# An expert loop that begins with 48 full tiles while the last token group is still being dispatched, with twelve result buffers and an fp32 shared down product

## The chip, the cores and the metric

The kernel runs on one core of one Trainium2 chip. The metric is device time in microseconds (us), from a few runs of the same program; one further execution was taken with the hardware profiler, and all durations below come from it. Engines: PE (TensorE), DVE (VectorE), ACT (ScalarE), POOL (GpSimd), SP (SyncE, which here only issues DMAs). DMA engines move data between HBM and the on-chip buffer, issued from SP's queue or, where rows are scattered by an index, from POOL's.

## The reference

Cross attention on 32 x 64 tokens of width 256, then a mixture of 16 experts with 6 chosen per token and one shared expert, both with residual and a layer norm without parameters:

```python
def _L0_xattn_ref(hidden_states, memory_tokens, memory_mask):
    scores = einsum('bsd,bmd->bsm', hidden_states, memory_tokens) * scale
    attn = softmax(where(memory_mask, scores, -1e30))
    return einsum('bsm,bmd->bsd', attn, memory_tokens)      # 0 where no key is valid

def _L0_ffn_ref(x, gate_w, w1, w2, shared_w1, shared_w2):   # H, I, E, TOP_K = 256, 176, 16, 6
    shared_out = _silu_and_mul(xf @ shared_w1.T) @ shared_w2.T          # inner width 352
    probs = softmax(xf @ gate_w.T)
    routing_weights, selected = top_k(probs, TOP_K)
    combine = zeros((T, E)).at[arange(T)[:, None], selected].add(routing_weights)
    act = _silu_and_mul(einsum('th,eoh->teo', xf, w1))
    return einsum('te,tei,ehi->th', combine, act, w2) + shared_out

x = x + tanh(g_xattn[0]) * _L0_xattn_ref(_layernorm(x), ctx_2048, mask_BxS2_bk0)
x = x + tanh(g_ffn[0]) * _L0_ffn_ref(_layernorm(x), gate_w, w1, w2, shared_w1, shared_w2)
```

## The kernel before, in words

All is fp32. To get fp32 accuracy from the faster fp32r products, a product is split: both factors become a high part (an fp32r cast, by ACT) and a low part (the difference, by DVE), and `split_product` (L412) issues three matmuls, high x high, high x low and low x high.

**First stage, four groups of 512 tokens.** For each group: attention, the second norm (`norm_x2`), the normed rows turned (`transpose_x2n`) and split, router logits, the choice of 6 experts (`route`), the place of each row in its expert's list (`rank` on PE, `place` on DVE), the shared expert (`shared_up`, `shared_act`, `shared_down`). `dispatch` (POOL, L1128) then writes the group's rows to a DRAM array `slots`, in which every expert has a region of its own: 24 indirect DMAs a group (4 tiles of 128 rows x 6 choices, L1136), 96 in all. Between these, ACT and DVE split the weights of all experts: `high(m)`/`low(m)` for the first layer (W1h, W1l), `high2(q)`/`low2(q)` for a quarter of the second layer (W2h, W2l).

**Table.** After the last group is placed, `make_table` (DVE, L937) counts each expert's tiles of 128 rows and lists for 111 tile numbers the expert and the row at which the tile begins. PE turns the list into a row (L570), ACT stores it as integers (L764, `tile_table`). SP writes a tile of padding behind each expert's last row (L375).

**Second stage, the expert loop, 111 tiles.** `slot_tiles` runs a step for each tile, 12 steps a turn: the first turn written out, then a loop over turns, then a rest. Each engine reads the turn's 12 numbers into registers at the turn's start. In a step SP loads a tile of `slots` into one of 12 `tokens` buffers (L392); PE turns the rows of the next tile (L586), multiplies the tile with W1 (L600), turns the hidden part (L611) and multiplies an older tile with W2 (L624 to L628); ACT and DVE split and gate; ACT copies the result to one of 4 `y` buffers (L799); POOL adds it to one of three DRAM sums with an accumulating indirect DMA, the scatter (L1152). SP loads tile j into its buffer when the scatter of tile j - 12 has landed. `tokens` shares its memory with `rows`, out of which the dispatch reads, so SP waits for all 96 dispatches before the first load:

```python
            sp.wait_ge(table_read, 1)                                   # L380
            for k in range(2):
                sp.wait_ge(dispatched[k], NDISP * NGRP // 2)
            sp.wait_ge(pads_stored, 16 * (5 + E))
```

**End.** SP waits for the scatters, loads the three sums of each group (L400), DVE adds them, and SP stores the output (L405). What sets the order everywhere is the order of the code, engine by engine; semaphores tie the engines.

Of the kernel before, what the change touches and what calls it, by code (L numbers as in the profile page):

```python
# [19 lines left out]
Q2 = 4  # L20
SI = 352
# [7 lines left out]
RY = 4  # L29
# [8 lines left out]
PIECES = 3 + E  # L38
# [8 lines left out]
def sparse_block(nc, x, ctx_n, ctx_t, mask, gates, gate_w, w1, w1s, w2, w2s, consts, sel, out):  # L47
# [8 lines left out]
    with ExitStack() as stack:  # L56
# [23 lines left out]
        xTh2, xTl2 = sb("xTh", [P, 2, KC * GT], f32r), sb("xTl", [P, 2, KC * GT], f32r)  # L80
        xTh, xTl = xTh2[:, 0, :], xTl2[:, 0, :]
        y = sb("y", [P, G, D])
        chosen = sb("chosen", [P, 2, G, E], f16)
# [17 lines left out]
        sb("spacer", [P, D])  # L101
        sb("spacer_2", [P, D])
        x_in = sb("x_in", [P, 2, G, D])

        W1sh = sb("W1sh", [P, KC, 2 * SI], f32r)
        over = ExitStack()
        raw_shared = allocator(over)("raw_shared", [P, KC, 2 * SI])
        over.close()
        W1sl = sb("W1sl", [P, KC, 2 * SI], f32r)
# [15 lines left out]
        tile_of = sb("tile_of", [P, 6])  # L125
        W2sh = sb("W2sh", [P, SC, D], f32r)
        over = ExitStack()
        raw2_shared = allocator(over)("raw2_shared", [P, SC * D])
        over.close()
        W2sl = sb("W2sl", [P, SC, D], f32r)  # L130
        act_s = sb("act_s", [P, 2, GT])
        hsh, hsl = sb("hsh", [P, SC, GT], f32r), sb("hsl", [P, SC, GT], f32r)
# [27 lines left out]
        def logit_ps(g):  # L160
# [8 lines left out]
        table_ps = bank[0:1, 2, 0:2 * P].rearrange("p (q n) -> p q n", q=2)  # L169
# [6 lines left out]
        piece_in = [sem(f"piece_in_{m}") for m in range(PIECES)]  # L176
        raw2_in = [sem(f"raw2_in_{h}") for h in range(2)]
# [25 lines left out]
        s_up_done, s_tanh_made, s_act_made, s_high_made, s_low_made = (  # L203
            sem("s_up_done"), sem("s_tanh_made"), sem("s_act_made"), sem("s_high_made"), sem("s_low_made"))
# [5 lines left out]
        scattered = [sem(f"scattered_{k}") for k in range(RY)]  # L210
# [17 lines left out]
        def slot_tiles(eng, step, turn=None, drain=DRAIN):  # L228
# [7 lines left out]
            with eng.Fori(1, end) as i:  # L236
                regs = turn(i)
                for k in range(U):
                    step(i * U + k, k, i, regs)
            regs = turn(end)  # L240
            for k in range(ST - end * U + drain):
                step(end * U + k, k, end, regs)

        turns_made = [0]

        def turn_values(eng, i, before, row, most):
# [962 lines left out]
```

## Time and profile before

| | us |
|---|---|
| median of 3 runs | 466.56 (465.1 to 467.38) |
| the profiled execution's own time | 464.73 |
| its span, first to last instruction | 462.5 |
| mean granted TensorE clock, as a share of full speed | 0.873 |
| busy in the span: PE, DVE, POOL, ACT | 349.8, 318.2, 276.9, 207.8 |

The profiled execution lies 2.23 us above its span and 1.83 us below the median. A stretch is best read in the page's picture of 40 slices (11.6 us each): the first stage fills the slices up to about 160 us, the expert loop those from about 188 to 431 us, the end the last three.

### The profile page before, as it was taken

Reading aid. Unit: us, or ns where it says so; the run is one execution under the profiler, and the core shown is the slowest. Engines: PE = TensorE matmul, PEld = TensorE weight load, DVE = VectorE, ACT = ScalarE, POOL = GpSimd, SP = SyncE. Lnnn points to the kernel's source line nnn. Section 1 sums busy time; section 2 is a strip of 40 time slices with the busy share of each in tenths; the row PEclk is TensorE's granted clock in tenths of the full one; section 3 lists DMA queues with packets and bytes.
Section 4 is the critical chain, followed back from the end, with each engine's and each line's share of the span. In section 5 each row is a group of like instructions: output and inputs, shape, how many; then the busy total and the mean of one; then the engine's idle time right before and its main releaser. Section 6 shows DMA issues by size and latency. Waiting matters only on the chain.

```text
span 462.5 us, 9343 instructions
## 1 busy us (share of the span) xinstructions
PE 349.8 (76%) x2239; PEld 322.3 (70%) x2240; DVE 318.2 (69%) x1010; ACT 207.8 (45%) x580; POOL 276.9 (60%) x211
## 2 busy tenths in 40 slices
PE   1869759789697600899989899898989899898100
PEld 1657658587584500798989899898989899897000
DVE  4875996887848740487868878787878778786044
ACT  1541426346314610365656556565656566565000
POOL 0000777777777885086767767676768767676300
PEclk9985968959857865799999999999999999999655
DMA  7589357954899822567887878687787878775698
GB/s 242 178 271 371 140 177 258 289 196 151 165 263 346 290 97 97 155 102 128 135 137 120 142 119 137 114 142 131 119 147 124 132 122 137 120 118 59 125 347 298
DMA packets 66202, 80.26 MB, mean 174 GB/s; under 512 B 6786, under 2 KB 60164, under 8 KB 66182
## 3 DMA queue, kind: packets, MB, share of 16 engines
q1 hardware_dynamic: 45590, 51.30, 37.1%
q0 software_dynamic: 20592, 28.72, 36.6%
q8 instruction: 9, 0.15, 0.1%
q14 instruction: 11, 0.09, 0.1%
HBM read 40.00 MB, written 39.99 MB: 173 GB/s over the span
## 4 chain that ended last, share of the span: by engine, by line
PE 56%; POOL 14%; issue 12%; DVE 8%; DMA 4%; SPq 3%; ACT 2%; POOLq 1%; DVEq 0%; ACTq 0%
POOL slots L1136 14%; PE bank L414 9%; PE bank L416 9%; PE bank L415 9%; PE bank L586 6%; PE bank L624 3%; PE bank L627 3%; PE bank L628 3%; PE bank L625 3%; PE bank L626 3%; SPq L400 3%; PE bank L611 3%; PE bank L612 3%; DMA part<-sum_z 2%; PE bank L470 2%
## 5 line engine op out<-in xcount | busy, mean ns | idle before, releaser
L1136 POOL DMA_INDIRECT slots<-rows,place_ids x96 | 105.6, 1100 | 75.7 <-issue 75.4
L414 PE MATMUL bank<-W1h,xTh 128*128 x222 | 82.0, 369 | 0.6 <-DVE xTl L1087 0.6
L1152 POOL DMA_INDIRECT sum_x<-y,tokens x37 | 57.1, 1542 | 32.9 <-DMA sum_y<-y,tokens 15.2
L1152 POOL DMA_INDIRECT sum_y<-y,tokens x37 | 57.0, 1542 | 29.9 <-ACT y L799 18.0
L586 PE MATMUL bank<-const,tokens 128*128 128x128 f32 x222 | 43.4, 278 | 38.1 <-DMA tokens<-slots 26.9
L416 PE MATMUL bank<-W1h,xTl 128*128 x222 | 72.2, 325 | 0.0
L415 PE MATMUL bank<-W1l,xTh 128*128 x222 | 71.9, 324 | 0.0
L1087 DVE TENSOR_TENSOR xTl<-bank,xTh 128x256 fp32r<-128x256 f32 x111 | 47.1, 425 | 34.2 <-ACT xTh L779 31.2
L1152 POOL DMA_INDIRECT sum_z<-y,tokens x37 | 57.0, 1541 | 17.1 <-DMA sum_x<-y,tokens 11.2
L788 ACT ACTIVATE gated<-bank 128x176 f32<-128x176 f32 x111 | 35.3, 318 | 61.9 <-PE bank L416 61.9
L779 ACT CAST xTh<-bank 128x256 fp32r<-128x256 f32 x111 | 41.9, 378 | 35.0 <-PE bank L586 34.8
L586 PEld LDWEIGHTS bank<-const,tokens 128*128 128x128 f32 x222 | 27.3, 143 | 40.2 <-DMA tokens<-slots 27.3
L1098 DVE SCALAR_TENSOR_TENSOR gated<-gated,bank 128x176 f32<-128x176 f32 x111 | 37.5, 338 | 25.7 <-ACT gated L788 25.4
L1101 DVE SCALAR_TENSOR_TENSOR hidden<-gated,tokens,bank 128x176 f32<-128x176 f32 x111 | 44.1, 397 | 16.1 <-DVE gated L1098 0.2
L799 ACT COPY y<-bank 128x256 f32<-128x256 f32 x111 | 41.5, 374 | 29.1 <-PE bank L628 29.1
L414 PEld LDWEIGHTS bank<-W1h,xTh 128*128 128x128 f32 x222 | 42.3, 190 | 2.5 <-issue 1.0
L415 PEld LDWEIGHTS bank<-W1l,xTh 128*128 128x128 f32 x222 | 42.6, 192 | 0.0
L416 PEld LDWEIGHTS bank<-W1h,xTl 128*128 128x128 f32 x222 | 42.2, 190 | 0.0
L792 ACT CAST hTh<-bank 128x256 fp32r<-128x256 f32 x111 | 41.5, 374 | 0.5 <-PE bank L612 0.4
L624 PE MATMUL bank<-W2h,hTh 112*128 x111 | 40.6, 366 | 0.5 <-DVE hTh L1109 0.5
L1109 DVE TENSOR_TENSOR hTh<-bank,hTh 64x128 fp32r<-64x128 f32 x111 | 32.5, 293 | 1.5
L1107 DVE TENSOR_TENSOR hTl<-bank,hTh 112x128 fp32r<-112x128 f32 x111 | 31.4, 283 | 0.4 <-ACT hTh L792 0.4
(151 smaller groups left out, 840.4 us busy)
## 6 DMA issues: line engine op xcount, KB each, us to landing
tokens<-slots SPq DMA_DIRECT2D x111, 144.0 KB, 2.5
raw<-in_w SPq DMA_DIRECT2D x16, 352.0 KB, 5.4
slots<-pad_rows SPq DMA_DIRECT2D x17, 144.0 KB, 6.1
x_in<-in_x SPq DMA_DIRECT2D x4, 512.0 KB, 6.0
ctxT_in<-in_ctx_t SPq DMA_DIRECT2D x4, 512.0 KB, 5.0
ctx_in<-in_ctx_n SPq DMA_DIRECT2D x4, 512.0 KB, 4.1
sum_x<-x_in SPq DMA_DIRECT2D x4, 512.0 KB, 3.6
sum_z<-pad_rows SPq DMA_DIRECT2D x1, 2048.0 KB, 9.9
```

Of the source, the lines that this page charges most:

```text
L414: nc.tensor.matmul(dst, lh, rh, start=start, stop=False)
L415: nc.tensor.matmul(dst, lh, rl, start=False, stop=False)
L416: return nc.tensor.matmul(dst, ll, rh, start=False, stop=stop)
L586: end = nc.tensor.transpose(gT_ps[:, k1 % 2, c * P:(c + 1) * P], tokens[:, k1, c * P:(c + 1) * P], identity)
L624: nc.tensor.matmul(dst, h, of_expert(W2h, KA, 0), start=True, stop=False)
L779: nc.scalar.copy(xTh[:, (k1 % 2) * 2 * P:(k1 % 2 + 1) * 2 * P], gT_ps[:, k1 % 2, 0:2 * P]).then_inc(c_xTh_made, 1)
L792: nc.scalar.copy(hTh[:, (k - 1) % 2, :, :], hT_ps[:, (k - 1) % 2, 0:IC * P].rearrange("p (c n) -> p c n", c=IC)).then_inc(c_hTh_made, 1)
L799: nc.scalar.copy(y[:, k2, :], y_ps[:, k % 2, 0:D]).then_inc(c_y_made, 1)
L1087: nc.vector.tensor_tensor(xTl[:, at], gT_ps[:, k1 % 2, 0:2 * P], xTh[:, at].bitcast(f32), ALU.subtract).then_inc(c_xTl_made, 1)
L1101: nc.vector.scalar_tensor_tensor(out=hidden[:, k % 2, :], in0=g, scalar=tokens[:, k, bass.ds(e + D, 1)], in1=gu_ps[:, k % 2, I:2 * I], op0 ...
L1136: nc.gpsimd.indirect_dma_start(out=slots, out_offset=bass.IndirectOffsetOnAxis(ap=place_ids[:, g % 2, t, r:r + 1], axis=0), in_=rows[:, g ...
L1152: nc.gpsimd.indirect_dma_start(out=sums[k % 3], out_offset=bass.IndirectOffsetOnAxis(ap=token_ids[:, k, IDC:IDC + 1], axis=0), in_=y[:, k ...
```

## The change

The loop's tiles are taken from two tables. `early_table` lists up to 48 tiles that are full after three groups; `late_table` lists, after the last group, what those left over, 111 numbers in all as before. SP begins to load after the dispatch of the third group, writes the paddings after the first 12 loads, and waits for the last dispatch and the paddings ahead of the fifth turn only. `rows` is cut in two so that the fourth group's rows (`rows_1`) lie apart from `tokens`. There are twelve result buffers, eight of them over `xTh_1` and `xTl_1`; a scatter waits for the one three tiles before it, as before. The shared expert's down product takes one fp32 matmul for three split ones, without its casts and differences and without a split of its weights. The second-layer splits go in the order 2, 0, 1, 3, two of them ahead of the table. The sums and the output are moved with four consecutive rows in a partition, where they had rows 128 apart. The diff, cut:

```diff
-RY = 4
+EARLY = 48
+Q2_ORDER = (2, 0, 1, 3)
...
-        rows = allocator(over)("rows", [P, 2, G, ROW])
+        tokens = allocator(over)("tokens", [P, U, ROW])
         over.close()
-        tokens = sb("tokens", [P, U, ROW])
+        rows = [sb("rows_0", [P, G, ROW])]
+        sb("tokens_rest", [P, U - G, ROW])
+        rows.append(sb("rows_1", [P, G, ROW]))
...
-            sp.wait_ge(pad_at_made, 1)
...
-            store_shared(3, 0)
-            store_shared(3, 1)
             sp.wait_ge(table_read, 1)
-            for k in range(2):
-                sp.wait_ge(dispatched[k], NDISP * NGRP // 2)
-            sp.wait_ge(pads_stored, 16 * (5 + E))
+            sp.wait_ge(dispatched[0], NDISP * 2)
+            sp.wait_ge(dispatched[1], NDISP)
...
-                    sp.wait_ge(scattered[k % RY], (i * (U // RY) + k // RY - U // RY + 1) * 16)
+                    sp.wait_ge(scattered[k], i * 16)
                 sp.dma_start(tokens[:, k, :], slots[bass.ds(at[k], P), :]).then_inc(loaded[k], 16)
+                if static and j == U - 1:
+                    store_shared(3, 0)
+                    store_shared(3, 1)
+                    store_pads()
...
+            def all_rows_placed():
+                sp.wait_ge(dispatched[1], NDISP * 2)
+                sp.wait_ge(pads_stored, 16 * (5 + E))
+            slot_tiles(sp, step, lambda i: turn_values(sp, i, 0, 1, E * CAP), before_late=all_rows_placed)
...
-                                 sums[a][g * GT:(g + 1) * GT, :].rearrange("(t p) d -> p t d", p=P)
+                                 sums[a][g * GT:(g + 1) * GT, :].rearrange("(p t) d -> p t d", p=P)
...
-                    end = split_product(outs_ps[h][:, t, :], hsh[0:r, c1, tok], hsl[0:r, c1, tok],
-                                        W2sh[0:r, c1, :], W2sl[0:r, c1, :], c1 == 0, c1 == SC - 1)
+                    end = nc.tensor.matmul(outs_ps[h][:, t, :], hid_s[0:r, c1, tok], W2s[0:r, c1, :],
+                                           start=c1 == 0, stop=c1 == SC - 1)
...
             shared_tanh(n, 0)
-            for m in range(14, 17):
-                high(m)
-            shared_high(n, 0)
+            high(16)
+            high(17)
             shared_tanh(n, 1)
...
+            high2(0)
             shared_tanh(n, 2)
-            shared_high(n, 2)
+            act.wait_ge(x2_stored, 16 * NGRP)
+            high2(1)
             act.wait_ge(table_turned, 1)
-            nc.scalar.copy(tile_table[:, :, :], table_ps[:, :, 0:SW]).then_inc(table_read, 1)
+            nc.scalar.copy(tile_table[:, :, 0:EARLY], table_ps[:, 0:2, 0:EARLY])
+            nc.scalar.copy(tile_table[:, :, EARLY:SW], table_ps[:, 2:4, 0:SW - EARLY]).then_inc(table_read, 1)
+            high2(2)
             shared_out(n, 0)
             shared_out(n, 1)
+            high2(3)
...
-                    wait(act, scattered[k2], (i * (U // RY) + (k - 2) // RY) * 16)
-                    nc.scalar.copy(y[:, k2, :], y_ps[:, k % 2, 0:D]).then_inc(c_y_made, 1)
+                    nc.scalar.copy(y_row((k - 2) % U), y_ps[:, k % 2, 0:D]).then_inc(c_y_made, 1)
...
             route(n)
-            low(13)
+            early_table()
             place(n)
-            make_table()
             shared_act(n, 0)
...
+            late_table()
+            low(15)
...
-                wait(pool, scattered[(k - 3) % RY], (i * (U // RY) + (k - 3) // RY + 1) * 16)
+                wait(pool, scattered[(k - 3) % U], (i + (k - 3) // U + 1) * 16)
```

`early_table` and `late_table` are made of the same small DVE operations as `make_table` (a count, a comparison, a sum, a prefix sum in four steps, two reductions); the late one takes the tiles already used out of each expert's count and adds them to its first row.

The order of SP's queue around the first loads, before (L310 is the shared result of group 3, L372 reads where the paddings go, L251 reads the turn's numbers):

```order
L304 DMA sum_x<-x_in 128x4x256
L310 DMA sum_y<-y 128x2x256 x2
L372 TENSOR_LOAD pad_at
L375 ISA
L375 DMA slots<-pad_rows 128x288
```

and now (L264 reads the turn's numbers, L395 loads a tile):

```order
L313 DMA sum_x<-x_in 128x4x256
L319 DMA sum_y<-y 128x2x256 x2
L264 TENSOR_LOAD tile_table
L395 ISA
L395 DMA tokens<-slots 128x288
```

The first loads stand where the paddings stood; the paddings and the last shared results follow behind the twelfth load.

ACT at the end of the first stage, before (L686 is the shared expert's tanh, L694 its cast, L703 W1's, L709 and L710 a quarter of W2's, L764 the table, L699 the shared result):

```order
L694 CAST hsh<-act_s 128x512
L686 ACTIVATE act_s<-bank 96x512
L694 CAST hsh<-act_s 96x512
L764 CAST tile_table<-bank 1x240
L709 CAST W2h<-raw 112x4x256
L710 CAST W2h<-raw 128x4x256
L709 CAST W2h<-raw 112x4x256
L710 CAST W2h<-raw 128x4x256
L699 COPY y<-bank 128x512 x2
L709 CAST W2h<-raw 112x4x256
```

and now (L707 tanh, L724 and L725 a quarter of W2, L773 and L774 the two tables, L713 the shared result, L786 the loop's first step):

```order
L725 CAST W2h<-raw 128x4x256
L707 ACTIVATE hid_s<-bank 96x512
L724 CAST W2h<-raw 112x4x256
L725 CAST W2h<-raw 128x4x256
L773 CAST tile_table<-bank 1x2x48
L774 CAST tile_table<-bank 1x2x72
L724 CAST W2h<-raw 112x4x256
L725 CAST W2h<-raw 128x4x256
L713 COPY y<-bank 128x512 x2
L724 CAST W2h<-raw 112x4x256
L725 CAST W2h<-raw 128x4x256
L786 CAST xTh<-bank 128x256 x2
```

Two quarters of W2 come ahead of the table, one behind it, and only the last stands between the shared result and the loop.

DVE after the last group's routing now (L923 is the end of `route`, L952 to L975 `early_table`, L931 the start of `place`); in the kernel before, one W1 difference (L980) stood in this gap and the whole table behind `place`:

```order
L970 TENSOR_REDUCE tile_of<-wide 128x1
L971 TENSOR_REDUCE tile_of<-wide 128x1
L972 SCALAR_TENSOR_TENSOR used<-used,full 128x16
L974 TENSOR_SCALAR tile_of<-tile_of 128x1
L975 TENSOR_SCALAR tile_of<-tile_of,rows_before 128x1
L931 TENSOR_TENSOR wide<-bank,base 128x64
L933 TENSOR_TENSOR base<-bank,base 128x16
L934 TENSOR_TENSOR wide<-wide,chosen 128x64
L936 MAX places<-wide 128x8 x4
L938 TENSOR_SCALAR place_ids<-places 128x4x6
L1003 SCALAR_TENSOR_TENSOR hid_s<-hid_s,bank 128x512
```

The early table stands ahead of `place`, and the shared expert's first gating (L1003) no longer has a table ahead of it.

## Rows read from the trace of the kernel before

**Rows 1.** The page's 40 slices: busy tenths of PE and of POOL
```profile
PE   1869759789697600899989899898989899898100
...
POOL 0000777777777885086767767676768767676300
```

**Rows 2.** Waits: engine line <- releaser: us in total, times, longest; second row SP's queue
```profile
PE bank L586 <- DMA tokens<-slots: 26.9, 1, 26.9
...
SPq L382 <- DMA slots<-rows,place_ids: 22.6, 1, 22.6
```

**Rows 3.** Timeline of POOL, the dispatches (start us, us, line, idle before)
```profile
47.17 1.15 POOL L1136 DMA_INDIRECT slots<-rows,place_ids  x1 [46.74 <-issue]
...
141.35 0.97 POOL L1136 DMA_INDIRECT slots<-rows,place_ids  x1 [0.30 <-issue]
...
154.80 6.44 POOL L1136 DMA_INDIRECT slots<-rows,place_ids  x1 [0.30 <-issue]
...
180.77 0.98 POOL L1136 DMA_INDIRECT slots<-rows,place_ids  x1 [0.30 <-issue]
```

**Rows 4.** Timeline of DVE, ACT and PE from the last group's place to the loop
```profile
139.18 0.22 DVE L926 TENSOR_TENSOR wide<-bank,base 128x64 f32<-128x64 f32 x1 [3.22 <-PE bank L484]
...
140.22 0.18 DVE L933 TENSOR_SCALAR place_ids<-places 128x24 uint32<-128x24 f32 x1
...
143.70 0.68 DVE L967 SCALAR_TENSOR_TENSOR act_s<-act_s,bank 128x512 f32<-128x512 f32 x1
...
153.40 0.34 ACT L764 CAST tile_table<-bank 1x240 int32<-1x240 f32 x1
...
155.77 4.62 DVE L987 TENSOR_TENSOR W2l<-raw,W2h 112x1024 fp32r<-112x1024 f32 x4
...
159.67 0.59 ACT L699 COPY y<-bank 128x512 f32<-128x512 f32 x1 [1.66 <-PE bank L416]
...
162.18 4.63 DVE L987 TENSOR_TENSOR W2l<-raw,W2h 112x1024 fp32r<-112x1024 f32 x4 [1.79 <-ACT W2h L710]
162.99 1.04 ACT L710 CAST W2h<-raw 128x1024 fp32r<-128x1024 f32 x1
...
188.34 0.66 PE L414 MATMUL bank<-W1h,xTh 128*128 x1 [0.58 <-DVE xTl L1087]
```

**Rows 5.** Chain that ended last (start us, us, what): the first load, two turn starts
```profile
184.33 2.20 DMA tokens<-slots
213.18 1.12 issue
238.82 1.47 issue
```

**Rows 6.** Timeline of POOL in the loop: a run of scatters (start us, us)
```profile
232.88 1.54 POOL L1152 DMA_INDIRECT sum_z<-y,tokens  x1 [1.28 <-DMA sum_x<-y,tokens]
...
238.42 1.54 POOL L1152 DMA_INDIRECT sum_z<-y,tokens  x1 [0.30 <-issue]
```

**Rows 7.** Timeline of PE in the first stage: fp32 readout, split down product and their successors
```profile
99.45 0.56 PE L414 MATMUL bank<-W2sh,hsh 96*128 96x256 f32 x1
...
103.30 0.40 PE L414 MATMUL bank<-xTh,W1sh 128*128 128x512 f32 x1
...
115.31 1.89 PE L454 MATMUL bank<-ctx_in,probsT 128*128 128x256 f32 x8
116.84 0.58 PE L414 MATMUL bank<-xTh,W1sh 128*96 128x512 f32 x1
```

**Rows 8.** Chain at the end: the last scatter, the last load of sums
```profile
431.25 3.77 DMA sum_z<-y,tokens
...
447.93 8.73 DMA part<-sum_z
```

**Rows 9.** Busy time by stretch: stretch, its length, PE, PEld, DVE, ACT, POOL, clock, DMA share, GB/s
```profile
12.00:14.00 2.00, 0.85 (x3) 0.77 (x4) 1.85 (x9) 1.00 (x1) 0.00 (x0) 1.00 1.03 401
...
440.00:452.00 12.00, 0.00 (x0) 0.00 (x0) 4.90 (x4) 0.00 (x0) 0.00 (x0) 0.50 1.08 350
```

More of the change, by code:

```diff
@@ L209, in sparse_block @@
         loaded = [sem(f"loaded_{k}") for k in range(U)]
[L210 removed]
+        scattered = [sem(f"scattered_{k}") for k in range(U)]
         c_xT_done, c_xTh_made, c_xTl_made = sem("c_xT_done"), sem("c_xTh_made"), sem("c_xTl_made")
@@ L235, in slot_tiles @@
             end = ST // U
[L236 to L239, printed above, removed]
+            for a, b in (((1, EARLY // U), (EARLY // U, end)) if before_late else ((1, end),)):
+                with eng.Fori(a, b) as i:
+                    regs = turn(i)
+                    for k in range(U):
+                        step(i * U + k, k, i, regs)
+                if b < end:
+                    before_late()
             regs = turn(end)
@@ L346, in _ @@
             load_x(2)
-            for m in range(9, 13):
+            for m in range(8, 12):
                 load_piece(m)
@@ L568, in _ @@
             pe.wait_ge(table_made, 1)
-            for q in range(2):
+            for q in range(4):
                 end = nc.tensor.matmul(table_ps[:, q, :], tile_of[:, 4 + q:5 + q], identity, start=True, stop=True)
@@ L657, in norm_x2 @@
                 for t in (2, 3):
-                    end = nc.scalar.activation(rows[:, g % 2, t, 0:D], x_tile(g, t), ACT.Identity,
+                    end = nc.scalar.activation(rows[g % 2][:, t, 0:D], x_tile(g, t), ACT.Identity,
                                                bias=shift2[:, t:t + 1], scale=newton[:, 1, 7, t:t + 1])
@@ L724, in _ @@
             high(3)
-            high(4)
             norm_x2(0)
@@ L734, in _ @@
                 shared_tanh(n, 0)
-                for m in range(5 + 3 * n, 8 + 3 * n):
+                for m in range(4 + 4 * n, 8 + 4 * n):
                     high(m)
-                shared_high(n, 0)
                 exp_scores(n + 1)
@@ L1008, in _ @@
             make_bias(slice(G, T))
-            nc.vector.memset(rows[:, :, :, IDC:ROW], 0.0)
+            for of_group in rows:
+                nc.vector.memset(of_group[:, :, IDC:ROW], 0.0)
+            nc.vector.memset(used[:, E:E + 1], 0.0)
             chained(nc.vector.memset(pad_rows[:, :], 0.0))
@@ L1042, in _ @@
                 score_max(n + 1)
-                shared_low(n, 0)
-                if n == 0:
-                    low(4)
-                low(3 * n + 5)
-                low(3 * n + 6)
+                for m in range(4 * n + 4, 4 * n + 7):
+                    low(m)
                 shared_act(n, 1)
-                shared_low(n, 1)
                 attend(n + 1)
```

226 lines of the change are left out of this document (113 added, 113 removed).

## Prediction

> **What bounds the kernel now.** I read the picture of slices first [rows 1]: PE is near full from slice 16 to 36, and empty in the two slices before, while POOL works on without a gap. Then the waits [rows 2]: PE's longest wait for one thing is 26.9 us for the first loaded tile, and SP's longest is 22.6 us for dispatches. Then POOL's own order [rows 3]: the first dispatch starts at 47.17, the 73rd, which is the first of the last group, at 141.35, the last at 180.77, each 1.28 us after the one before where nothing disturbs it; POOL ends at 181.75. The first load leaves at 184.33 and takes 2.20 us [rows 5], the first expert product starts at 188.34 [rows 4]. So there are three stretches in a row: a first stage that ends with POOL's queue, the loop, and an end of 31 us. Inside the loop PE is the limit: from one turn's start to the next 25.64 us pass [rows 5], 1.47 of them a pause in which PE reads its numbers, the other 24.17 twelve tiles at 2.01 us. POOL keeps up with that: left alone, it issues three scatters in 238.42 - 232.88 = 5.54 us, 1.85 us each [rows 6].
>
> **The start of the loop.** The change lets the first 48 tiles go before the last 24 dispatches are done. What is late in place of them? Four things, taken in turn.
> *The table.* It was stored at 153.40 to 153.74 [rows 4]. The early table fits in DVE's wait for the ranks, 3.22 us, where one difference of W1 leaves: `make_table` cost 143.70 - 140.40 = 3.3 us [rows 4], the early one has about as many small operations, so I price it at 3.5 us, hidden but for 0 to 1 us. The late one, some 4 us by the same scale, stands behind the first gating, so PE gets that gating 3.3 us earlier and waits a little for the table instead. I leave the table at 150 to 155; with 2.2 us of load the tiles are there by 157, ahead of the rest.
> *The shared result.* PE may start the loop's products only after the copy that ended at 159.67 + 0.59 = 160.26 [rows 4]. Its chain loses the casts and differences and gains a late table ahead of the last gating; I keep 160.3, with bounds of 157 and 163.
> *The second-layer weights.* DVE's last differences ended at 166.81 [rows 4], hidden today under POOL. Three quarters now come ahead of the shared result; the fourth is cast behind it (two casts of 1.04) and its difference costs half of 4.63: 160.3 + 2.0 + 2.3 = 164.6.
> *The loop's own first steps* stand behind these on ACT and DVE: one split of rows, about half a microsecond. So the first product starts at about **165.2**, 23.1 us earlier, with bounds of 162 and 168.
>
> **Twelve tiles, then POOL.** The scatters still stand behind all dispatches on POOL's queue. Loop tiles 0 to 11 need no scatter: there are twelve token buffers and now twelve result buffers. Tile 12 is loaded when the scatter of tile 0 has landed, 3.77 us after it starts by the last scatter [rows 8], and 2.2 us later it is there: POOL's end + 0.3 + 3.8 + 2.2. Where does POOL end? The dispatches are the same 96 and stay back to back if each group is placed in time; place and dispatch are now nearly tied (placed at 140.40, dispatched at 141.35 [rows 3, 4]). The fp32 down product shifts placing a little. Six pieces of it stand between logits and the next ranks: 103.30 - 99.45 = 3.85 us, 0.64 a piece at PE's low clock [rows 7]. Four fp32 products of the same shape took 116.84 - 115.31 = 1.53 us, 0.38 each at the high clock, so 0.38 to 0.77 a piece: from 1.6 us less to 0.8 us more per group, and less does not help, since POOL has no earlier gap. Over three groups 0 to 2.4 us; I take 1. DVE differences hold POOL up (the dispatch at 154.80 took 6.44 us, through the 4.62 us of differences [rows 3, 4]); all of W2's remain, two of W1's and the three hidden ones leave, worth up to 1 us. POOL ends at 182.5 (181 to 184), and tile 12 can be turned at 188.8. PE wants it at 165.2 + 22.8 = 188.0: the first turn lasts 213.18 - 188.34 = 24.84 us, and the turning of tile 12 comes one tile of 2.01 us before its end. So the two ends meet, and tile 12 is turned at about **189**, where before it was 211.2: **22 us** gained, with bounds of 20 and 24. This is also the most that twelve buffers allow while POOL's end stays, so an earlier start would bring nothing.
> After that POOL is behind by some three tiles, and catches up: 12 x 1.85 = 22.2 us a turn against PE's 25.64. PE then goes on at its pace, and the last scatter comes 22 us earlier too. The twelve result buffers have no price and no gain of their own beyond that: ACT's copies wait for PE alone today.
>
> **The end.** After the last scatter lands, 435.02, twelve loads and four stores of 512 KB follow, until 462.5; the last load lands at 447.93 + 8.73 = 456.66 [rows 8]. Rows of a partition change from four runs of 1 KB to one of 4 KB. With 1 KB runs 350 GB/s were moved while the queues were full; a stretch of loads of W1, whose runs are 2.75 KB, reached 401 GB/s [rows 9]. By then twelve loads and three stores, 7.9 MB, take 19.7 us in place of 22.5: **3 us** less, bounds 0 and 5.
>
> The Trainium skill speaks against this term: "DMA: Bandwidth & Descriptors", Specifications, puts HBM at about 358 GB/s for a core, and full rate at runs of 512 bytes or more. By that the end is at its limit already and the term is 0. The 401 GB/s [rows 9] do not agree with such a limit, so I keep the 3 us.
>
> **The rest** costs nothing: fewer casts on ACT and differences on DVE in the first stage are hidden under POOL's queue, and if that cover went the three removed pairs would still be savings; SP's paddings move behind the twelfth load, where SP waits for scatters until about 187 anyway.
>
> **The sum.** Span 462.5 - 22 - 3 = 437.5; with the 2.23 us outside it 439.7, against 464.73 for the profiled execution. That execution lies 1.83 us under the median of the three runs; the new median should lie between 439.7 and 441.5. I say **441**.
>
> **The rivals.**
> *The end stays at 350 GB/s.* Then the twelve loads and three stores take 22.5 us as now, and the time is 444. For it: the rate is flat for 12 us. Against it: the 401 GB/s. Chance 0.2. The skill's limit named above is the reason for its size.
> *POOL does not catch up.* If a scatter in a backlog cost 2.13 us, its mean spacing in the loop, in place of 1.85, the 111 scatters behind 182.5 would end at 182.5 + 111 x 2.13 + 3.8 = 423 in place of 435: 12 us gained, with the end's 3 us a time of 451. Against it: three scatters in 5.54 us. Chance 0.08.
> *The start is late.* If the loaded W2 or the table hold the first product until 171, tile 12 comes at 194, 17 us gained, 446. Nothing in the trace waits for W2's loads, but ACT now asks for them 8 us earlier. Chance 0.1.
> *The change does not take effect*, because some wait still ties the first tile to the last dispatch: only the end's 3 us, 463. I find no such wait. Chance 0.03.
> *Slower: fp32 products hold PE at its low clock in the first stage.* If PE's clock stayed at 1.2 GHz there, the twelve down pieces of a group would take 0.77 us each, where three split products take half of 0.64 at the high clock: 12 x 0.45 = 5.4 us. The 36 shared up products have 512 columns where those have 256, so 0.43 us each in place of 0.21: 7.7 more. Beyond some 6 us a group (four groups against 25 us of gain) the change loses; at the full 13 us it would give up to 441 + 52 = 493, less what runs at the low clock already. Against it: the fp32 readout ran at the high clock in the middle of the stage [rows 7]. Chance 0.04.
>
> **How the numbers follow.** The forecast has 0.55: its own bounds are 436 (24 and 5 gained) to 445. The range takes in the late start and the flat end and half of POOL's case: 435 to 450. What stays outside is the slow case, the case without effect and the tails. A measurement of this kernel can tell some 0.5%, 2.3 us, from no change. Faster by more than that: 0.93, all but the last two rivals; slower 0.04; within it 0.03.
>
> **What would show it.** Right: the first load at 150 to 156 and the first product near 165; a dispatch on POOL beside PE's products until about 182; one wait of PE of 0 to 3 us for a load at the end of the first turn and none later; scatters 1.85 us apart for about forty tiles from 182; turns of 25.6 us; above 380 GB/s at the end. Wrong: a first load after 160, PE waiting for loads in the second and third turn, a gap on POOL before the last group's dispatch of more than 3 us, or a rate of 350 GB/s at the end.

## The result, and the profile after

The changed kernel takes 444.59 us (median of 4 runs, 441.84 to 445.8) against 465.83 us (4 runs, 464.53 to 467.38): a ratio of 0.9535, 95% interval 0.9478 to 0.9591. That is faster, inside the forecast range of 435 to 450, and 3.6 us above the forecast of 441. The execution that was profiled was the longest of the four, 445.8 us with a span of 444.0; a second profile of the same kernel, among the experiments, has a span of 439.1 and the time 440.89. Both are read here, since they differ where the forecast was short.

The page's slices of the changed kernel, busy tenths of PE and POOL, answer to [rows 1]; the two empty slices of PE are gone, and POOL works on beside a busy PE:

```profile
PE   1898778978959749979989898999989899998100
...
POOL 0000477677777797787788776675867677676400
```

Its waits (engine, line, releaser: us in total, times, longest), to be held against the 26.9 us of [rows 2]:

```profile
PE bank L607 <- DMA tokens<-slots: 3.2, 1, 3.2
```

Its timeline from the last group's place to the second turn (start us, us, engine, line; in brackets the idle time before), which answers to [rows 3, 4]:

```profile
49.18 1.15 POOL L1157 DMA_INDIRECT slots<-rows,place_ids  x1 [48.75 <-issue]
83.07 0.97 POOL L1157 DMA_INDIRECT slots<-rows,place_ids  x1 [2.53 <-DVE place_ids L938]
147.32 0.97 POOL L1157 DMA_INDIRECT slots<-rows,place_ids  x1 [0.92 <-DVE place_ids L938]
152.17 1.04 ACT L724 CAST W2h<-raw 112x1024 fp32r<-112x1024 f32 x1 [3.78 <-DMA raw<-in_w]
156.67 0.22 ACT L773 CAST tile_table<-bank 1x96 int32<-1x96 f32 x1
156.87 7.88 POOL L1157 DMA_INDIRECT slots<-rows,place_ids  x1 [0.31 <-issue]
157.01 6.89 DVE L1018 TENSOR_TENSOR W2l<-raw,W2h 112x1024 fp32r<-112x1024 f32 x6
167.22 0.66 PE L434 MATMUL bank<-W1h,xTh 128*128 x1 [5.05 <-DVE xTl L1108]
...
185.70 0.98 POOL L1157 DMA_INDIRECT slots<-rows,place_ids  x1 [0.30 <-issue]
193.66 0.69 PE L607 MATMUL bank<-const,tokens 128*128 128x128 f32 x2 [3.17 <-DMA tokens<-slots]
...
252.76 1.54 POOL L1173 DMA_INDIRECT sum_y<-y,tokens  x1 [1.86 <-ACT y L806]
```

The first product starts at 167.22 in place of 188.34. Tile 12 is turned at 193.66, 17.5 us earlier than the 211.2 of before, and that is the only wait of PE for a load. POOL, which is behind by then, issues scatters 1.85 us apart until about 250.9 and then waits for results again: it has caught up.

The second profile of the same kernel, the same places:

```profile
47.23 1.15 POOL L1157 DMA_INDIRECT slots<-rows,place_ids  x1 [46.81 <-issue]
165.31 0.66 PE L434 MATMUL bank<-W1h,xTh 128*128 x1 [5.04 <-DVE xTl L1108]
181.21 0.97 POOL L1157 DMA_INDIRECT slots<-rows,place_ids  x1 [0.30 <-issue]
189.88 0.44 PE L607 MATMUL bank<-const,tokens 128*128 128x128 f32 x2 [1.44 <-DMA tokens<-slots]
```

Here the first dispatch starts where it did before [rows 3], 47.2, and the last ends at 182.2 where the first profile has 186.7. PE waits 1.44 us for tile 12 and 0.78 us for the tile behind it.

The end, as the chain of waits has it, in the first profile and then in the second (start us, us, what), against [rows 8]:

```profile
415.14 3.78 DMA sum_z<-y_over_xTh,tokens
...
425.00 13.42 DMA part<-sum_z
```

```profile
411.00 3.79 DMA sum_z<-y_over_xTh,tokens
...
420.98 12.52 DMA part<-sum_z
```

From the landing of the last scatter to the end of the span 25.1 and 24.3 us pass, where it was 27.5.

### The profile page after: what moved, and what is told of

The parts are those of the page before. It is cut to its first block, busy times and chain, and to the rows that moved or that the text cites. A ratio compares the mean times of both kernels' runs of the same rounds, so it can differ in the third digit from the quotient of the medians.

```text
span 444.0 us, 9109 instructions
## 1 busy us (share of the span) xinstructions
PE 358.5 (81%) x2195; PEld 326.0 (73%) x2196; DVE 314.7 (71%) x1021; ACT 200.7 (45%) x568; POOL 276.9 (62%) x211
## 4 chain that ended last, share of the span: by engine, by line
PE 64%; DMA 10%; SPq 8%; DVE 8%; issue 5%; POOL 2%; ACT 2%; POOLq 0%; DVEq 0%
PE bank L434 9%; PE bank L436 9%; PE bank L435 9%; PE bank L607 5%; DMA sum_x<-x_in 4%; SPq L330 4%; DMA part<-sum_z 3%; PE bank L647 3%; PE bank L650 3%; PE bank L648 3%; PE bank L651 3%; PE bank L649 3%; PE bank L634 2%; PE bank L635 2%; PE bank L490 2%
## 5 line engine op out<-in xcount | busy, mean ns | idle before, releaser
L786 ACT CAST xTh<-bank 128x256 fp32r<-128x256 f32 x111 | 41.8, 378 | 14.8 <-PE bank L607 14.7
L607 PEld LDWEIGHTS bank<-const,tokens 128*128 128x128 f32 x222 | 27.5, 143 | 15.8 <-issue 12.3
L1173 POOL DMA_INDIRECT sum_x<-y_over_xTh,tokens x19 | 29.3, 1543 | 8.2 <-DMA sum_y<-y,tokens 3.4
L1173 POOL DMA_INDIRECT sum_z<-y,tokens x18 | 27.7, 1541 | 7.8 <-issue 4.7
L1173 POOL DMA_INDIRECT sum_y<-y_over_xTl,tokens x18 | 27.7, 1541 | 7.1 <-issue 2.5
L539 PE MATMUL bank<-W2s,hid_s 128*128 128x256 f32 (+1 forms) x96 | 29.7, 470 | 2.8 <-DVE hid_s L1005 2.8
```

Of the source, the lines that this page charges most:

```text
L607: end = nc.tensor.transpose(gT_ps[:, k1 % 2, c * P:(c + 1) * P], tokens[:, k1, c * P:(c + 1) * P], identity)
L786: nc.scalar.copy(xTh[:, (k1 % 2) * 2 * P:(k1 % 2 + 1) * 2 * P], gT_ps[:, k1 % 2, 0:2 * P]).then_inc(c_xTh_made, 1)
L1173: nc.gpsimd.indirect_dma_start(out=sums[k % 3], out_offset=bass.IndirectOffsetOnAxis(ap=token_ids[:, k, IDC:IDC + 1], axis=0), in_=y_row(k ...
```

## The experiments

In each the edit is against the changed kernel, where nothing else is said. Ratios are to the kernel before, timed on the same chip. The changed kernel's own 444.68 us and 0.9542 are from one chip; several of the experiments ran on others, and for these the ratio is the better comparison.

### The same kernel again

> The changed kernel once more, nothing edited. Its first trace has the first dispatch at 49.18 us where the kernel before has it at 47.17, and the readout of the first group at 3.78 us where it was 1.99. Theory A (the program itself sets PE's clock there): the readout again takes about 3.8 us, the first dispatch starts at 49 to 49.4, the last ends at 186 to 187.5, and the time is 444 to 446. Theory B (an accident of one execution): the readout takes 2.0 to 3.8, the first dispatch starts anywhere from 47 to 49.4, the last ends 183 to 187.5, and the time goes with it, 441 to 446.

444.68 us (6 runs, 440.89 to 447.34), ratio 0.9542 (0.9492 to 0.9592). The profiled execution was the shortest, 440.89. The first readout took 3.21 us, the first dispatch started at 47.23 and the last ended at 182.2: theory B. The first stage is not the same in two executions of one program.

Where POOL's late end in the first profile comes from can be read group by group, against the kernel before. The first profile's PE (start us, us, line):

```profile
23.65 3.78 PE L474 MATMUL bank<-ctx_in,probsT 128*128 128x256 f32 x8 [0.68 <-ACT probsT L693]
54.24 3.19 PE L474 MATMUL bank<-ctx_in,probsT 128*128 128x256 f32 x8
64.39 1.97 PE L482 MATMUL bank<-const,rows 128*128 128x128 f32 x8 [2.98 <-DVE rows L856]
71.26 5.47 PE L539 MATMUL bank<-W2s,hid_s 96*128 96x256 f32 x12
76.16 0.99 PE L434 MATMUL bank<-xTh,W1sh 128*128 128x512 f32 x1
```

and the same places of the kernel before (these rows were not shown above):

```profile
23.32 1.99 PE L454 MATMUL bank<-ctx_in,probsT 128*128 128x256 f32 x8 [0.73 <-ACT probsT L671]
51.89 1.89 PE L454 MATMUL bank<-ctx_in,probsT 128*128 128x256 f32 x8
61.21 1.21 PE L462 MATMUL bank<-const,rows 128*128 128x128 f32 x8 [3.90 <-DVE rows L851]
67.42 0.56 PE L414 MATMUL bank<-W2sh,hsh 96*128 96x256 f32 x1
71.41 0.63 PE L414 MATMUL bank<-xTh,W1sh 128*128 128x512 f32 x1
```

The readout of the first group takes 1.8 us more, and the first place is 2.0 us later. In the second group the readout takes 1.3 us more, the turning of the rows 0.8, and the six pieces of the down product 76.16 - 71.26 = 4.90 where 18 split products took 71.41 - 67.42 = 3.99, so 0.9: together 3.0, and the second place is 3.05 us further behind. The third and fourth group add 0.7 and 0.1, although their six pieces take 0.3 and 0.9 us more than the split products did. So of the 5.8 us by which the last group is placed later in this execution, about 2.1 are the down products; the rest is work that the change did not touch, at a slower pace: the first readout takes nearly twice its time.

### Rows 128 apart at the end again

```diff
-                                 sums[a][g * GT:(g + 1) * GT, :].rearrange("(p t) d -> p t d", p=P)
+                                 sums[a][g * GT:(g + 1) * GT, :].rearrange("(t p) d -> p t d", p=P)
```

(and the same for the output)

> The changed kernel with its sums and its output moved as before, rows 128 apart in a partition (runs of 1 KB in place of 4 KB); everything up to the last scatter is the same. Theory A (long runs bring the rate at the end): 350 GB/s again in place of 396 to 405, and 2 to 3 us slower than the changed kernel. Theory B (the end is at the limit of the memory anyway, the rate has another reason): the same time within 0.5 us.

447.93 us (6 runs), ratio 0.9624 (0.9577 to 0.9671), 3.25 us over the changed kernel's median on the same chip; the two intervals overlap a little, so the trace decides. Busy time by stretch at the end (stretch, length, PE, PEld, DVE, ACT, POOL, granted clock, DMA share, GB/s), this kernel and then the changed one, second profile:

```profile
419.00:433.00 14.00, 0.00 (x0) 0.00 (x0) 7.35 (x6) 0.00 (x0) 0.00 (x0) 0.50 1.08 349
```

```profile
421.00:434.00 13.00, 0.00 (x0) 0.00 (x0) 7.82 (x7) 0.00 (x0) 0.00 (x0) 0.50 1.02 403
```

349 GB/s with runs of 1 KB, as before [rows 9], and 403 with 4 KB. From the last landing, at 413.01, the end takes 27.4 us in place of 24.3. Theory A, and the prediction's 3 us. The Trainium skill, "DMA: Bandwidth & Descriptors", Specifications, has about 358 GB/s for a core; 403 does not agree. The Trainium skill, "HBM Reference", Specifications (TRN2), says that a core that streams alone measures well above that share, about 425; the one core at work here reached 403, above the share and short of 425.

### Six dispatches among the scatters

```diff
+                        if g < NGRP - 1 or t < G - 1:
+                            dispatch_row(g, t, r)
...
                     compute_op=ALU.add).then_inc(scattered[k], 16)
+                if static and j < U and j % 2 == 1:
+                    dispatch_row(NGRP - 1, G - 1, j // 2)
```

> The changed kernel with the last six of the 96 dispatches moved on POOL's queue: one behind every second scatter of the first turn. POOL does the same work, but its first scatter starts about 7.7 us earlier, at 179. Theory A (the end of the dispatches sets when tile 12 can be loaded, and PE waits for that and nothing else): PE's wait of 3.17 us for the load of tile 12 goes, everything behind it is 3 us earlier, 3 us faster than the changed kernel, POOL catches up by about 255. Theory B (from PE's first product on PE's pace sets the end, or POOL's backlog is hidden): no change within 0.5 us. Theory C (POOL falls behind, since the six cost 1.28 us each among the scatters): PE waits in the second turn in place of the first, no change or up to 3 us slower.

443.79 us (6 runs, 438.27 to 445.66), ratio 0.9436 (0.9366 to 0.9506), against 444.68 us and 0.9542 (0.9492 to 0.9592) for the changed kernel: by the medians 1 us less, by the ratios 5 (this one counts the three shortest of the six runs), with intervals that overlap. The time settles nothing. The trace (POOL and PE) does:

```profile
166.30 0.66 PE L434 MATMUL bank<-W1h,xTh 128*128 x1 [5.05 <-DVE xTl L1108]
175.82 1.57 POOL L1177 DMA_INDIRECT sum_x<-y_over_xTh,tokens  x1 [0.30 <-issue]
192.96 0.41 PE L607 MATMUL bank<-const,tokens 128*128 128x128 f32 x2 [1.55 <-issue]
```

The first scatter starts at 175.82, and PE has no wait for a load left; the row at 192.96 is the first of the second turn and waits only for PE's own numbers. Of theory A the wait and its cause hold, but its 3 us are not shown: PE's first product, at 166.30, is the limit now, and from there the second turn begins no earlier than in the second profile above, whose first product came at 165.31. Two limits lay within 3 us of each other.

### All 96 dispatches before the first load

```diff
-            sp.wait_ge(dispatched[1], NDISP)
+            sp.wait_ge(dispatched[1], NDISP * 2)
```

> The changed kernel with one number undone: SP waits for all 96 dispatches before the first load, as in the kernel before, where the changed one waits for 72. Table, buffers, fp32 product and end are as changed. Theory A (the early loads bring nearly the whole gain): first load at 188, first product at about 192.5, 4 us later than in the kernel before since POOL ends 5 us later, no wait at tile 12; the gain of about 17 us at the last scatter becomes a loss of 4, and with the end's 2.4 us the time is 465 to 468, that of the kernel before or 2 us more. Theory B (buffers or the removed casts bring a part by themselves): 450 to 460.

463.6 us (10 runs), ratio 0.9969 (0.9933 to 1.0006): the kernel before, within 0.7%, with a first product at 188.59 and a last dispatch that ends at 181.9. PE waits for the first tile as it did before [rows 2]:

```profile
186.79 1.47 PE L607 MATMUL bank<-const,tokens 128*128 128x128 f32 x4 [27.25 <-DMA tokens<-slots]
```

What is left of the gain, 1.5 us by the medians (465.15 for the kernel before), is no more than the end's part. Theory A: the early loads carry the rest. It lies 1.4 us under the expected 465; in the execution that was profiled POOL ended as in the kernel before and not 5 us later.

### One fp32r product for the shared down product

```diff
-                    end = nc.tensor.matmul(outs_ps[h][:, t, :], hid_s[0:r, c1, tok], W2s[0:r, c1, :],
+                    end = nc.tensor.matmul(outs_ps[h][:, t, :], hid_s[0:r, c1, tok], W2sh[0:r, c1, :],
```

> The changed kernel with its shared down product as one fp32r matmul of the high parts (W2's shared weights and the hidden part rounded to fp32r, the low parts left out): PE time for these pieces falls to about a quarter, and ACT and DVE get nothing more than one cast of 128x768. In the traces of the changed kernel six fp32 pieces between the logits and the ranks took 4.2 to 5.3 us at PE's low clock, and ten at the end of the first stage 4.6 to 6.1 us. Theory A (the fp32 product is what makes the changed kernel's median 4 us longer than forecast, by late places and a late shared result): no gap on POOL before the second and third group, last dispatch done by 181.5, first product by 162, PE's wait for tile 12 remains about 3 us, and the time is 2 to 4 us less, with less spread. Theory B (the fp32 product is paid by slack, PE's clock before it decides): place up to 3 us earlier in a group but POOL ends as in the undisturbed trace, 182, and the median changes by less than 1 us.

443.44 us (6 runs), ratio 0.9496 (0.9454 to 0.9538). By the medians about 1 us less than the changed kernel, by the ratios 2, with intervals that overlap; theory A had 2 to 4, so the time does not decide between the two. The trace (PE and POOL):

```profile
23.66 3.78 PE L477 MATMUL bank<-ctx_in,probsT 128*128 128x256 f32 x8 [0.68 <-ACT probsT L696]
48.54 1.15 POOL L1163 DMA_INDIRECT slots<-rows,place_ids  x1 [48.12 <-issue]
162.00 0.66 PE L437 MATMUL bank<-W1h,xTh 128*128 x1 [4.56 <-DVE xTl L1114]
183.00 0.97 POOL L1163 DMA_INDIRECT slots<-rows,place_ids  x1 [0.30 <-issue]
190.84 0.69 PE L610 MATMUL bank<-const,tokens 128*128 128x128 f32 x2 [6.06 <-DMA tokens<-slots]
```

The slow readout is there with cheap down products too, so these do not cause it. The first product comes at 162.00, 5.2 us before the first profile's. Of this PE gives 2.4 back by tile 12, where it waits 6.06 us in place of 3.17; the other 2.8 us, by which tile 12 is turned earlier, follow POOL's end, which came 2.7 earlier. So the earlier start itself brings nothing at tile 12, as the prediction said.

### The fp32 down product in the kernel before

The edit is against the kernel before; the casts and differences of the hidden part go too.

```diff
-                    end = split_product(outs_ps[h][:, t, :], hsh[0:r, c1, tok], hsl[0:r, c1, tok],
-                                        W2sh[0:r, c1, :], W2sl[0:r, c1, :], c1 == 0, c1 == SC - 1)
+                    end = nc.tensor.matmul(outs_ps[h][:, t, :], hid_s[0:r, c1, tok], W2s[0:r, c1, :],
+                                           start=c1 == 0, stop=c1 == SC - 1)
```

> The kernel before with this one part of the change: the shared down product as one fp32 matmul, without the casts and differences of the hidden part. There the end of POOL's dispatches sets the start of the loop one to one. Theory A (0.9 us more per group at PE's low clock, as 4.90 us for six fp32 pieces stand against 3.99 us for 18 split ones, mostly in POOL's slack): the last dispatch 0 to 2 us later, the time 0 to 2 us longer. Theory B (the fp32 product makes the first stage longer by 4 us or more): the time 4 us longer. Theory C (the three removed pairs of casts and differences weigh more): up to 1 us faster.

467.51 us (12 runs) against 466.55 (17), ratio 1.0028 (0.9998 to 1.0058): 0 to 2.7 us longer, 1.3 by the ratio, which is not clear of zero. That is theory A's size; theory B is out, and theory C all but out. In this trace the last dispatch ends at 181.5, as before, so the added time is not to be seen in the one execution that was profiled.

### The last tanh ahead of the weights' casts

Six dispatches among the scatters, and besides:

```diff
-            high2(0)
             shared_tanh(n, 2)
+            high2(0)
```

> The run with six dispatches among the scatters, and besides ACT's last tanh of the shared expert ahead of the first quarter of the second-layer weights, which waited 3.8 to 5.8 us for its load and held that tanh. Theory A (with POOL's end out of the way PE's first product sets the end, and it hangs on that tanh): shared result 2 to 3 us earlier, first product at about 163.5 where it was 166.3, no wait of PE for tile 12, 2 to 3 us less than with the dispatches moved alone, 4 less than the changed kernel. Theory B (the weights' own load and casts set the first product): within 0.5 us of the run with the dispatches moved alone.

439.48 us (6 runs, 437.44 to 441.88), ratio 0.9424 (0.9381 to 0.9467), below the changed kernel's interval. First product at 162.42, first scatter at 174.50, and the second turn begins at 188.80 in place of 192.9:

```profile
162.42 0.65 PE L434 MATMUL bank<-W1h,xTh 128*128 x1 [4.30 <-DVE xTl L1108]
174.50 1.57 POOL L1177 DMA_INDIRECT sum_x<-y_over_xTh,tokens  x1 [0.31 <-issue]
188.80 0.41 PE L607 MATMUL bank<-const,tokens 128*128 128x128 f32 x2 [1.19 <-issue]
```

Theory A. The changed kernel's first quarter of W2 waits for its load, 3.8 us in the first profile, ahead of the last tanh on ACT's queue, and so holds the shared result and PE's first product. By the traces that costs 4 us here, where POOL's end is out of the way: 192.96 becomes 188.80. The times alone do not show it, since against the run with six dispatches moved the medians give 4.3 us and the ratios 0.6, and the tanh was not moved alone.

### Four result buffers

```diff
-            return y_rings[k // G][:, k % G, :]
+            return y[:, k % G, :]
...
+                    wait(act, scattered[(k - 6) % U], (i + (k - 6) // U + 1) * 16)
```

> The changed kernel with four result buffers in place of twelve, as the kernel before has: the copy of tile 4's result waits for the scatter of tile 0. Theory A (twelve result buffers are what lets PE run twelve tiles ahead of POOL): PE stops at about its ninth tile, near 182, until the first scatter has landed at 186, and tile 12 is turned at about 195 in place of 190; 4 to 6 us slower than the changed kernel. Theory B (the token buffers alone set the limit, result buffers have no price): no change within 0.5 us.

449.6 us (6 runs), ratio 0.964 (0.9601 to 0.968): 5 us slower, theory A. ACT's copies and PE's second turn:

```profile
185.53 0.37 ACT L807 COPY y<-bank 128x256 f32<-128x256 f32 x1 [8.56 <-DMA sum_x<-y,tokens]
...
198.25 0.41 PE L607 MATMUL bank<-const,tokens 128*128 128x128 f32 x2 [1.29 <-issue]
```

The fifth copy waits 8.56 us for the first scatter, and the second turn begins at 198.25 in place of 192.9.

### No differences of the second layer's weights on DVE

```diff
                 nc.scalar.copy(W2h[:, at, 1, :], raw2[:, at, 1, :]).then_inc(high2_made, 1)
+                nc.scalar.copy(W2l[0:KA, at, 0, :], raw2[0:KA, at, 0, :])
+                nc.scalar.copy(W2l[:, at, 1, :], raw2[:, at, 1, :]).then_inc(low2_made, 1)
...
-            for q in range(E // Q2):
-                low2(q)
```

> The changed kernel with the differences of the second-layer weights left out on DVE: ACT casts the raw weights into the low part's place instead, eight more casts of 1.05 us, so the low parts are wrong and the loop starts some 8 us later. What is looked at is POOL alone: with the differences one dispatch took 7.4 to 7.9 us and a later one 2.4 to 2.8, where others take 0.97. Theory A (a difference of two operands in the on-chip buffer on DVE holds a dispatch on POOL until it is done): no dispatch of the last group takes over 2 us, and the last starts 8 us earlier, at 173 to 174 if the first starts at 47. Theory B (the two long dispatches are slow for another reason, such as the loads of the weights or the queue being full): one still takes over 6 us, POOL ends at 182.

The time, 444.82 us in the one run, says nothing here, since the kernel leaves out the differences and has eight more casts. POOL in the last group:

```profile
155.91 0.97 POOL L1157 DMA_INDIRECT slots<-rows,place_ids  x1 [0.30 <-issue]
...
176.35 0.97 POOL L1157 DMA_INDIRECT slots<-rows,place_ids  x1 [0.30 <-issue]
```

No dispatch of the last group takes over 1.5 us. The last group begins at 146.37 and ends at 177.32, 30.95 us; in the first profile of the changed kernel it ran from 147.32 to 186.68, 39.36. The differences cost POOL 8.4 of their 9.25 us: theory A. (The expected 173 to 174 was for a first dispatch at 47; this execution had the slow readout, 3.78 us.) The Trainium skill, "SBUF — State Buffer", SBUF: two separate sides, says that a DVE operation with two inputs there and a GpSimd operation that reads there shut each other out for a whole instruction. By that rule a dispatch and a difference should not overlap; the trace agrees in that one dispatch takes 7.88 us beside six differences of 6.89 us in all, and ends only behind them.

### Dummy products in PE's waits

```diff
+            def dummies(g, n):
+                at = bank[:, 2 if g else 6, 2 * P:3 * P]
+                for _ in range(n):
+                    nc.tensor.matmul(at, identity, const[:, C_IDENT:C_IDENT + P], start=True, stop=True)
```

> The changed kernel with dummy products added on PE where it waits in the first stage: 12 of 128x128x128 in fp32 ahead of the first transposes, 10 a group ahead of the turning of the normed rows, 5 a group ahead of the logits, into unused bank columns. They add work and change no result. Theory A (PE's clock in the first stage decides when the groups are placed, and this, through POOL's end, is what spreads the changed kernel over 441 to 447 us): the readout of the first group takes 2.0 us, the six fp32 pieces 2.3 to 3 us in place of 4.2 to 5.3, the first dispatch starts by 45, POOL ends by 181, and the time is 2 to 4 us less, with less spread. Theory B (the clock does not follow what PE does there, or the first stage hangs on DVE, ACT and loads): first dispatch at 47 to 49 or later, no change, or slower by the 2 to 3 us that the added products may take.

439.78 us (6 runs, 437.27 to 441.77), ratio 0.9433 (0.9403 to 0.9464), 5 us less than the changed kernel where 2 to 4 were expected, for work that computes nothing. PE and POOL:

```profile
23.10 3.78 PE L479 MATMUL bank<-ctx_in,probsT 128*128 128x256 f32 x8 [0.67 <-ACT probsT L702]
36.46 0.40 PE L498 MATMUL bank<-gate_parts_r,xTh 128*128 128x32 f32 x2 [0.53 <-DVE xTl L903]
45.42 1.15 POOL L1166 DMA_INDIRECT slots<-rows,place_ids  x1 [45.00 <-issue]
94.98 2.84 PE L547 MATMUL bank<-W2s,hid_s 96*128 96x256 f32 x12
179.21 0.98 POOL L1166 DMA_INDIRECT slots<-rows,place_ids  x1 [0.30 <-issue]
186.99 0.69 PE L616 MATMUL bank<-const,tokens 128*128 128x128 f32 x2 [4.33 <-DMA tokens<-slots]
```

A pair of logit products takes 0.40 where it took 0.61, the third group's six down pieces 2.84 where they took 4.5 to 5.5 (the second group's still 4.5); the dispatches start at 45.42 and end at 180.2, without a gap between groups. One part of theory A was wrong: the first readout still took 3.78 us. And the runs still lie 4.5 us apart, where they lay 6.4 apart, so PE's pace in the first stage is not shown to be all of the spread.

### The three together, with six and with twelve dispatches moved

The first has the edits of the last three sections that made it faster: six dispatches among the scatters, the tanh first, the dummies. In the second the dispatches of two tiles of rows stand behind every third scatter of the first three turns, which are written out on POOL:

```diff
+                        if g < NGRP - 1 or t < G - 2:
...
+                if static and j < 3 * U and j % 3 == 2:
+                    dispatch_row(NGRP - 1, G - 2 + j // (TOPK * 3), j // 3 % TOPK)
```

> Three edits together on the changed kernel: six dispatches among the first turn's scatters, the last tanh ahead of the weights' casts, and the dummy products of the first stage. Theory A (the three act on three different limits, POOL's end, PE's start and the first stage's clock, and add up until POOL's total work is the limit): first product at about 158, first scatter at 173, PE waits up to 4 us for loads in the second turn since POOL is behind, median 434 to 437. Theory B (POOL's total of dispatches and scatters is the limit already): the same 439.5 to 440 that the second and third edit gave.

> The same, with twelve dispatches moved, one behind every third scatter of the first three turns. POOL's work is the same but lies where it has slack: 12 scatters and 4 dispatches are 27.3 us a turn against PE's 25.7, with a start some 8 us earlier. Theory A: first scatter at 165 to 169, no wait of PE for loads in the first three turns, the last scatter lands some 10 us earlier than in the changed kernel, median 431 to 434. Theory B (scatters and dispatches in turn cost more than alone, or the pads and shared results hold the first scatter): as the kernel with six, or longer.

431.8 us (6 runs), ratio 0.9273 (0.9238 to 0.9308), and 428.68 us (7 runs), ratio 0.9194 (0.9155 to 0.9233): both faster than expected, 3 to 4% below the changed kernel. In the first the second turn begins at 182.96 and PE waits for no load after those of the first two tiles, so the expected wait of up to 4 us did not come. Of the second no trace is read here.

## Why the prediction was right, point by point

**The gain's place: right.** One number on SP's queue carries it (463.6 us with it undone), the load of tile 12 after POOL's end limits it in both profiles, and POOL catches up. By the second profile the sum's steps stand as follows: first product 165.2 forecast, 165.31 measured; POOL's end 182.5 and 182.2; tile 12 turned at 189 and 189.9; span 437.5 and 439.1; time 439.7 and 440.89. From POOL's end to the turning of tile 12, 6.3 us were summed; 7.7 and 7.0 passed in the second and the first profile.

**POOL's end: the step that failed in the first profile.** The place of the groups was priced at 1 us, with bounds of 0 and 2.4, from the fp32 pieces at either pace of PE. The pieces' own price was about right (in the first profile 0.9, 0.3 and 0.9 us in three groups, against a bound of 0.8 each; in the kernel before 0 to 2.7 us by the experiment). But the last place was 1.7 us later in the second profile and 5.8 in the first, since the same slow pace takes the readout and the turning of rows as well, and place and dispatch were tied, as the prediction said: nothing absorbs it. POOL ended at 186.7, outside 181 to 184, and tile 12 came at 193.7, in place of 189 (187 to 191 by the bounds of 20 and 24 us gained). The rival of the late start has nearly these numbers, tile 12 at 194 and a time of 446, but not this path: the first product came at 167.22, inside its bounds of 162 to 168, and PE then waited for POOL's end. The measured time lies in the range because this was wide enough for a term that was too small.

**From one execution to the median: also mis-sized.** The step "the new median should lie between 439.7 and 441.5" took the profiled execution of before as typical, which it was for that kernel (464.73, a median of 465.83). Ten executions of the changed kernel lie between 440.89 and 447.34, with a median of 444.68, and the one that matches the sum is the shortest. In the two that have a trace, 4.5 us at POOL's end became 4.1 us at the last scatter's landing and 4.9 of span; for the other eight this is not shown. The traces of the experiments fit it, without proving it: where the first readout took 1.99 us, six kernels, the profiled execution was among the shorter half of its kernel's runs each time; where it took 3.78 us without dummies it was the longest of four and the second longest of six.

**The end: right.** 3 us forecast; 2.4 and 3.2 measured, and 3.1 by undoing it. The rival of 350 GB/s falls.

**The table and W2's loads: later than forecast in the first profile, at no price here.** The table came at 156.7 in the first profile (150 to 155 forecast) and 154.1 in the second. What held it and the last tanh was ACT's wait for W2's load, 3.8 to 5.8 us in eight traces (both profiles above, and six of the experiments with the same order on ACT) and 9.0 with the dummies; the prediction named it in the late start but gave it no place in the sum. By the traces it cost nothing while POOL's end was the limit and 4 us when it was not.

**Twelve result buffers: right.** The prediction counted them inside the 22 us, as what lets tiles 0 to 11 go without a scatter, with no gain beyond that; without them the same change is 5 us slower. That they have no price of their own no run shows.

**Differences on DVE: right.** They hold POOL for 8.4 us, and the last group's dispatches became 1.0 us shorter (39.36 us in place of 40.40 from the first one's start to the last one's end), as priced with up to 1 us.

**The other rivals.** That POOL does not catch up, that nothing takes effect and that fp32 makes it slower than before: none came.

## What to carry to other kernels

Where one queue gates a loop and the buffers let the loop run ahead, work out both limits, the queue's end plus its round trip and the consumer's own start, before shortening either: here they lay within 3 us. An earlier first product alone, like an earlier first scatter alone, brought about 1 us by the medians where both together brought 5; by the ratios it was 2, 5 and 5.5, so it is the waits in the traces and not the times that carry this. Put part of the gating queue's work behind the loop's first steps, where it has slack, rather than ahead of them. And before a median is forecast from one trace, look which stretches ran at PE's lower pace: in a stage that waits often, a few microseconds of it are luck.

## What the runs showed that was not expected

Products in PE's waits that compute nothing took 5 us off the whole. In the first stage the same instructions take different times from execution to execution: 1.99, 3.21 or 3.78 us for the first readout. In the first profile the granted clock does not tell why. The stretch from 22 to 26 us, with the slow readout, shows 1.00, as does that of the kernel before:

```profile
22.00:26.00 4.00, 3.33 (x10) 2.46 (x11) 1.67 (x10) 3.33 (x5) 0.00 (x0) 1.00 0.59 223
38.00:41.00 3.00, 3.00 (x16) 3.00 (x16) 0.46 (x1) 0.00 (x0) 0.00 (x0) 1.00 1.08 384
```

But this record cannot be right all along. From 38 to 41 us it shows 1.00 too, and there a pair of logit products takes 0.59 us, as in the kernel before at a granted clock of 0.50, where it takes 0.37 in the run with dummies at 1.00. Other traces do show the clock at the slow readout, the second profile (3.21 us) and the run with dummies (3.78 us):

```profile
24.00:27.00 3.00, 3.00 (x8) 1.88 (x8) 0.44 (x2) 1.20 (x2) 0.00 (x0) 0.50 0.15 59
22.00:26.00 4.00, 3.33 (x9) 2.37 (x9) 1.14 (x3) 2.77 (x5) 0.00 (x0) 0.50 0.41 159
```

So in these two the slow readout goes with the lower of PE's two levels (1.2 and 2.4 GHz); for the first profile that is read from the durations alone. The dummies ahead of the first transposes did not raise the clock there: in that run it is 0.50 from 18 to 28 us. What decides it in one execution and not in the next stays open.
